# Self attention: two of the norm's four chunks rounded by VectorE just ahead of their subtraction, the other two by ScalarE as they were

### Which function is being tuned?

```python
x_norm = _ln(x, norm1_w) * (1 + sc_msa) + sh_msa
def qkv(h):
    t = (h @ qkv_W).reshape(b, n, 3, H, HD)
    q, k, v = (t[:, :, 0], t[:, :, 1], t[:, :, 2])
    return (_apply_rope(q, cos, sin), _apply_rope(k, cos, sin), v)
...
self_out = _attn(q, k, v, attn_mask[None, None]).reshape(b, s, d) @ attn_out_W
x = x + g_msa * self_out
```

### Which lines change?

Chunks 2 and 3 are rounded by VectorE, in step 17, each directly ahead of its own subtraction. ScalarE no longer rounds them in step 16; it rounds chunks 0 and 1 in step 15 as before. The subtractions stay in steps 16 and 17.

```diff
-HIGH_AT, LOW_AT = (15, 15, 16, 16), (16, 16, 17, 17)
+HIGH_AT, LOW_AT = (15, 15, 17, 17), (16, 16, 17, 17)
...
             def norm_high(b, ch):
+                if ch >= KC // 2:
+                    return
                 if ch == 0:
                     act.wait_ge(dense_mm.sem, dense_mm.at(b, 0))
                 act.wait_ge(norm_full.sem, norm_full.at(b, ch + 1))
...
             def norm_low(b, ch):
+                if ch >= KC // 2:
+                    dve.wait_ge(norm_full.sem, norm_full.at(b, ch + 1))
+                    dve.tensor_copy(by_tile(xh[:, ch, :]), full(ch)).then_inc(nm.high.sem, 1)
                 dve.wait_ge(nm.high.sem, nm.high.at(b, ch + 1))
                 dve.tensor_tensor(by_tile(xl[:, ch, :]), full(ch), by_tile(xh[:, ch, :].bitcast(F32)), ALU.subtract).then_inc(nm.low.sem, 1)
```

### What does the profiler show before the change?

One profiled execution on the slowest core, in us unless ns is written; L12 is line 12 of the kernel. 1 busy time (PEld: TensorE's weight loads), 2 busy tenths in 40 slices (PEclk: granted clock), 3 DMA queues, 4 the chain that ended last, 5 costly groups with the idle time before them and its releaser, 6 DMA issues. The chain is left out here.

```text
span 2684.5 us, 45364 instructions
## 1 busy us (share of the span) xinstructions
PE 2469.3 (92%) x13712; PEld 1843.3 (69%) x13712; DVE 1569.3 (58%) x4076; ACT 1257.2 (47%) x2712; POOL 998.4 (37%) x1234
## 2 busy tenths in 40 slices
PE   7789999758999999999998699999699999999997
PEld 4367677546776767767675467776478888888886
DVE  3168787557667667666775387877445434442442
ACT  1155554338787777868778355454231111111110
POOL 0024444426666566665665234454201101110111
PEclk9889999979999999999999899999899999999999
DMA  9511221243233332323322212222232101100100
GB/s 272 154 64 58 79 77 49 81 132 100 64 96 79 93 103 60 107 69 99 97 66 74 70 60 90 73 71 80 90 106 71 34 17 51 51 20 31 51 35 16
DMA packets 129478, 207.43 MB, mean 77 GB/s; under 512 B 39904, under 2 KB 40673, under 8 KB 129265
## 3 DMA queue, kind: packets, MB, share of 16 engines
q1 hardware_dynamic: 119023, 171.36, 22.2%
q0 software_dynamic: 10240, 33.56, 3.3%
HBM read 115.87 MB, written 38.65 MB: 58 GB/s over the span
## 5 line engine op out<-in xcount | busy, mean ns | idle before, releaser
L1388 DVE CUSTOM_DVE_ANT_0 s_scores<-s_ps_score,s_mask_add 128x512 f32<-128x512 f32 x512 | 332.9, 685 | 262.8 <-PE s_ps_score L1469 258.8
L1273 POOL TENSOR_SCALAR s_probs<-s_probs,s_inv 128x512 f32<-128x512 f32 x512 | 348.4, 693 | 261.1 <-DVE s_inv L1395 259.9
L1315 ACT ACTIVATE s_probs<-s_scores,s_low_score 128x512 f32<-128x512 f32 x512 | 366.8, 721 | 95.9 <-DVE s_low_score L1388 72.0
L1649 ACT ACTIVATE m_hid<-m_ps_hid,m_b 128x512 f32<-128x512 f32 x128 | 88.3, 690 | 572.3 <-PE m_ps_hid L104 535.0
L1324 ACT COPY s_probs_t<-s_ps_turn 128x512 f32<-128x512 f32 x512 | 271.7, 582 | 114.7 <-PE s_ps_turn L1479 114.4
L798 POOL TENSOR_TENSOR x_probs<-x_probs,x_inv 128x308 f32<-128x308 f32 x256 | 194.7, 764 | 323.4 <-DVE x_inv L906 321.7
L1479 PEld LDWEIGHTS s_ps_turn<-ident,s_probs 128*128 128x128 f32 x2048 | 233.6, 141 | 97.2 <-issue 42.2
L1479 PE MATMUL s_ps_turn<-ident,s_probs 128*128 128x128 f32 x2048 | 272.8, 277 | 20.7 <-ACT s_probs_t L1324 17.1
L850 ACT ACTIVATE x_probs<-x_scores 128x308 f32<-128x308 f32 x256 | 118.0, 461 | 329.1 <-DVE x_scores L916 328.9
L1677 DVE CAST m_hh<-m_hid 128x512 fp32r<-128x512 f32 x128 | 54.3, 425 | 371.8 <-ACT m_hid L1649 371.8
L1621 POOL TENSOR_TENSOR m_res<-m_res,m_gated 128x512 f32<-128x512 f32 x32 | 41.5, 1296 | 485.9 <-DVE m_gated L1690 485.4
(11 more groups left out here) (165 smaller groups left out, 5346.7 us busy)
## 6 DMA issues: line engine op xcount, KB each, us to landing
s_stack<-s_high_part SPq DMA_DIRECT2D x512, 64.0 KB, 2.0
x_after_cross<-x_res POOLq DMA_DIRECT2D x64, 256.0 KB, 2.3
norm_x<-x_after_cross SPq DMA_DIRECT2D x16, 1024.0 KB, 8.1
s_stack<-s_with_cos SPq DMA_DIRECT2D x256, 64.0 KB, 2.0
p_w<-L_xcond_adaLN_W SPq DMA_DIRECT2D x9, 1024.0 KB, 14.5
norm_x<-x SPq DMA_DIRECT2D x8, 1024.0 KB, 5.3
x_res<-x SPq DMA_DIRECT2D x8, 1024.0 KB, 5.3
s_res<-x_after_cross SPq DMA_DIRECT2D x8, 1024.0 KB, 6.8
```

The costliest lines, as they stand in the source:

```text
L1273: pool.tensor_scalar(tile, tile, inv[:, n % PR:n % PR + 1], 0.0, ALU.mult, ALU.add).then_inc(probs_done.sem, 1)
L1315: act.activation(probs[:, n % PR, :], scores[:, n % 2, :], ACT.Exp, bias=low_score[:, n % PR:n % PR + 1], scale=-1.0, accum_out=sums[:, n ...
L1388: dve.tensor_tensor_reduce(scores[:, n % 2, :], score_ps[n % 2][:, :], mask_add[:, 2 * half + n % 2, :], 1.0, BIG, ALU.add, ALU.min, low_s ...
```

### How long did it take before?

| what | value |
|---|---|
| time, median of 3 runs | 2687.66 us (2684.66 to 2687.67) |
| the profiled execution's own time | 2686.17 us |
| its span | 2684.5 us |
| TensorE (PE) busy | 2469.3 us, 92% |
| VectorE (DVE) busy | 1569.3 us, 58% |
| ScalarE (ACT) busy | 1257.2 us, 47% |
| GpSimd (POOL) busy | 998.4 us, 37% |
| rounding of `xh` on ScalarE, L1302 | 32 instructions, median 614 ns |
| subtraction to `xl` on VectorE, L1364 | 32 instructions, median 685 ns |

### Did it help?

The edit cost 0.62% of the run time.

| | kernel before | kernel after |
|---|---|---|
| time, median of 4 runs | 2687.66 us (2684.66 to 2688.43) | 2703.32 us (2699.8 to 2708.49) |
| span of the profiled execution | 2684.5 us | 2698.1 us |
| mean granted TensorE clock in it | 0.971 | 0.968 |
| VectorE's cast of `xh` (L1367 after) | none | 16, median 420 ns, longest 669 ns |
| ScalarE's cast of `xh` (L1302, after L1304) | 32, median 614 ns | 16, median 610 ns |

The change makes the kernel slower by 0.62%: the ratio is 1.0062, with a 95% interval of 1.0046 to 1.0078. In a later comparison the same kernel took 2705.72 us beside 2687.19 us, ratio 1.0080 (1.0061 to 1.0098).

What follows compares the result with a forecast made beforehand. The prediction took TensorE to bound the self attention, waiting for VectorE's last `xl` where the change acts. Seven samples at 0.9 us each gave about 6.3 us more, to 2694.0 us, with a range of 2688.5 to 2698.5 us.

Steps and rivals of the forecast that it cites:

- VectorE's last `xl` holds TensorE up, and ScalarE's rounding does not: First dense tile, second half: TensorE waits 0.22 us for VectorE's last `xl`; ScalarE's casts of chunks 2 and 3 are off this path.
- the rival that the prediction named: ScalarE's rounding, not VectorE's, holds back the turns: 0.5 us a sample come back, about 2684 us; no separate chance given.
- Two casts are 0.8 to 1.2 us, about 0.9 us a sample: Right before the last `xl`, VectorE's two added casts take an estimated 0.8 to 1.2 us, summed as 7 x 0.9.
- The delay is not made up: In the next step but one VectorE waits 1.56 us for TensorE, so the lost time does not come back.
- The first sample's split costs about nothing in the lead-in: Seven of eight samples have the split inside the steps; the first has it in the lead-in, costing about nothing.
- TensorE only reaches the same wait sooner: ScalarE's earlier copies release TensorE's turn perhaps 0.4 us sooner, but it then only meets the wait for `xl` earlier.
- it stands still that much longer: At the last `xl` TensorE has no slack, so it waits longer by the two casts, 0.8 to 1.2 us.

### Why was the prediction wrong, point by point?

The prediction was 2694.0 us, a loss of 6.3 us, in a range up to 2698.5; the kernel took 2703.32 us, a loss of 15.7 us. The direction was right, the size less than half of the measured loss.

The main cause of the outcome is the two casts that VectorE now does right ahead of the last `xl`, for which TensorE waits. They cost twice. The first cost is 0.93 us of delay in each of seven samples, 6.5 us. The second is that TensorE stands still for 1.7 us there instead of 0.22, and after such a standstill its granted clock at times falls from 2.4 to 1.2 GHz, which costs 1.4 to 1.6 us each time: in three of seven samples of the change's first trace and in two of seven of its second, and in none with the kernel before. Both traces are of the change's fastest executions. The second cost is shown by a run that put five useless matmuls into the standstill of the changed kernel (behind a wait that keeps their output bank free) and changed nothing else: 2693.99 us, where the change itself took 2705.72 us on the same chip and the kernel before 2687.19 us.

- **VectorE's last `xl` holds TensorE up, and ScalarE's rounding does not: right.** With the rounding of the two chunks taken from ScalarE and given to nobody, the kernel took 2686.59 us beside 2686.52 us (ratio 0.9996, 0.9983 to 1.0009). This also rules out the rival that the prediction named, that ScalarE's rounding held back TensorE's turning of the probabilities and that 0.5 us a sample would come back without it.
- **Two casts are 0.8 to 1.2 us, about 0.9 us a sample: right.** The trace shows 0.67 and 0.42 us, and 0.92 to 0.93 us of delay in each sample. With VectorE's casts added and ScalarE's kept, the kernel took 2694.74 us, 8.2 us more than before.
- **The delay is not made up: right.** VectorE waits 1.57 us for TensorE two steps on, as before (1.56), and the delay is still there in the next sample.
- **The first sample's split costs about nothing in the lead-in: not contradicted.** The first score mask came 1.7 us sooner in the trace after, but its place differs by some microseconds from trace to trace, so nothing finer can be read.
- **"TensorE only reaches the same wait sooner" and "it stands still that much longer": the step that failed.** The prediction said that TensorE would wait longer for the last `xl`, by the two casts, and that its coming there sooner, since ScalarE is relieved, is worth nothing. Both sentences priced a standstill by the time that the work comes later, 7 x 0.9 = 6.3 us. Taken as a length, the standstill grows from 0.22 us by 0.94 us through VectorE's casts (1.16 us when they are added alone) and by another 0.54 us because TensorE arrives sooner (0.76 us when the rounding is only removed): together 1.70, and 1.72 us was measured. Neither part alone is followed by a fall of the clock in steps 17 and 18 of its trace; both together are. So taking the casts from ScalarE, worth nothing in itself, made the loss larger: the removal alone is 1.00, the addition alone 1.0027, both 1.0062 and 1.0080 in two comparisons. The prediction's sum had no term for the engine's speed after a wait; the filled standstill puts that term at 11.7 us of the 18.5 us lost on its chip.

The page "TensorE: Matmul & The Clock Gate" of the Trainium skill, section "Part 1: The HAM clock gate", says that TensorE's clock is gated to half or full rate by how busy the engine has been of late. By that rule the traces agree: matmuls that start 0.43 us apart instead of 0.23 after a standstill of 1.7 us, and no such fall in 14 samples where the standstill was filled. But it also fell in only 5 of the 14 samples with the standstill of 1.7 us, and no run here tells which.

What stays open: not each fall belongs to this wait. In the change's first trace two of the five came after the two turns of the loop, whose body holds two samples, where TensorE stands still for 1.8 and 2.1 us. The kernel before has the same standstills there (2.3 and 2.1 us) and no fall in its trace. Counted over all traces, none of four turns had a fall in the kernels where VectorE does not cast (the kernel before, and the one with the rounding only taken from ScalarE), and ten of twelve had one where it does (among them one turn of two in each trace with the filled standstill). That hints that VectorE's casts make those falls more frequent too, but these are single traces, no run tried it, and the mean clock of the kernel with VectorE's casts added and ScalarE's kept (0.9705) is not under that of the kernel before (0.9699). Nor does the length of one standstill decide alone: with the two casts moved two steps ahead, one fall came after only 0.81 us. How often the clock falls in an execution without a trace is known only through its mean. That a cast can be had for nothing at another place was not shown either: two steps ahead, beside GpSimd, the two took 2.11 us, and the kernel 2696.40 us.

### What carries over to other kernels?

When the engine that bounds a stage waits for another, count the wait twice: as time, and as a standstill after which TensorE may run at half rate; look at the granted clock and at the distance of the matmuls behind each longer gap. Relieving an engine off the path is not neutral when it lets TensorE arrive earlier at a wait that ends no sooner, since the standstill grows. And before a VectorE copy is put into a gap, look at what GpSimd does in that gap.

### What did the runs show of the hardware that was not expected?

- At the same place, after the same standstill of 1.7 us, the granted clock fell in some samples and not in others of one execution (three of seven, two of seven); after 1.16 us, 0.76 us, 0.55 us (twice) and 0.22 us it fell in none of seven each. With standstills of 0.8 us in two steps running, it fell once in seven samples.
- Five matmuls more for each sample on the engine that bounds the stage, 35 in all, made the changed kernel 11.7 us faster.
- A VectorE cast of 128 x 512 from fp32 to fp32r took 0.42 us alone, 0.67 us with a GpSimd operation running beside its first 0.39 us, and up to 1.51 us beside a whole one.
- The time of one unchanged kernel followed its mean granted clock: 2682.07 us at 0.972, 2698.50 us at 0.964.
